# A gated transformer stack on one core: an own order of work for the join of the first two groups, and three smaller moves

**Profiler page.** How to read it: one execution, slowest core, us unless ns; L and a number is a source line. 1 busy time by engine, 2 the same in 40 slices (tenths; PEclk the granted TensorE clock), 3 DMA queues, 4 the chain that set the end, 5 groups by cost and what they waited for, 6 DMA issues and landing times.

```text
span 432.3 us, 9104 instructions
## 1 busy us (share of the span) xinstructions
PE 385.1 (89%) x3564; PEld 311.3 (72%) x3564; DVE 292.6 (68%) x923; ACT 227.6 (53%) x400; POOL 86.4 (20%) x178
## 2 busy tenths in 40 slices
PE   0699879589999999999999999999999999988786
PEld 0487668467787778877777778877877787756676
DVE  3734655457787968775878769667669685588654
ACT  2547341594666427766655257945664265235531
POOL 4874200404020023121200105040000231400100
PEclk9999899689999999999999999999999999999999
DMA  6811000200000000110000000000000000000000
GB/s 193 217 42 50 2 3 0 71 0 1 2 3 2 2 1 24 29 44 2 2 2 2 2 0 24 26 0 2 2 3 2 0 3 24 2 0 2 1 2 26
DMA packets 16722, 8.77 MB, mean 20 GB/s; under 512 B 4760, under 2 KB 16424, under 8 KB 16552
## 3 DMA queue, kind: packets, MB, share of 16 engines
q1 hardware_dynamic: 16680, 8.19, 6.9%
HBM read 7.14 MB, written 1.05 MB: 19 GB/s over the span
## 4 chain that ended last, share of the span: by engine, by line
PE 61%; DVE 17%; POOL 8%; ACT 6%; issue 5%; DMA 1%; SPq 0%; POOLq 0%; DVEq 0%
PE ps L1591 8%; PE ps L1251 7%; PE ps L1258 7%; PE ps L1255 6%; PE ps L1252 6%; PE ps L1342 5%; PE ps L1395 4%; PE ps L1371 4%; PE ps L1502 3%; DVE b_nrm L884 3%; PE ps L1483 3%; PE ps L1359 3%; ACT probs L1139 2%; POOL b_rs L699 2%; DVE xs L859 2%
## 5 line engine op out<-in xcount | busy, mean ns | idle before, releaser
L697 POOL TENSOR_TENSOR b_rs<-b_mv,eps 128x4 f32<-128x4 f32 (+1 forms) x13 | 2.6, 200 | 243.3 <-DVE b_mv L878 243.3
L1145 ACT COPY qT<-ps 128x512 f32<-128x512 f32 x32 | 18.7, 585 | 44.8 <-PE ps L1371 44.8
L836 DVE TENSOR_SCALAR probs<-probs 120x512 f32<-120x512 f32 x64 | 25.9, 424 | 23.3 <-ACT probs L1139 21.5
L1591 PE MATMUL ps<-down_w,hid 128*128 128x128 f32 x320 | 40.2, 278 | 0.0
L1591 PEld LDWEIGHTS ps<-down_w,hid 128*128 128x128 f32 x320 | 37.7, 191 | 1.7 <-issue 0.7
L1139 ACT ACTIVATE probs<-ps 120x512 f32<-120x512 f32 x64 | 33.2, 598 | 3.3 <-PE ps L1342 3.3
L1231 ACT ACTIVATE hid<-ps 128x512 f32<-128x512 f32 (+1 forms) x50 | 25.4, 512 | 15.4 <-PE ps L1255 13.6
L1371 PEld LDWEIGHTS ps<-probs,v 120*64 120x64 f32 x512 | 28.5, 139 | 6.9 <-issue 6.9
L1395 PE MATMUL ps<-wo_s,qT 128*128 128x128 f32 x256 | 32.0, 279 | 0.6 <-DVE qT L855 0.6
L1342 PE MATMUL ps<-qT,kT 64*120 64x128 f32 x512 | 32.2, 275 | 0.0
L1371 PE MATMUL ps<-probs,v 120*64 120x128 f32 x512 | 32.1, 279 | 0.0
(11 more groups left out here) (268 smaller groups left out, 930.2 us busy)
## 6 DMA issues: line engine op xcount, KB each, us to landing
c_in<-in_ctx_dram SPq DMA_DIRECT2D x8, 240.0 KB, 3.2
x_in<-in_x_dram SPq DMA_DIRECT2D x4, 256.0 KB, 2.6
kT<-in_L_xattn_Wkv_dram SPq DMA_DIRECT2D x1, 1024.0 KB, 8.6
hid<-in_L_ffn_w_dram SPq DMA_DIRECT2D x2, 512.0 KB, 5.1
out_dram<-xs SPq DMA_DIRECT2D x3, 256.0 KB, 2.3
kT<-in_L_xattn_Wq_dram SPq DMA_DIRECT2D x1, 512.0 KB, 6.5
wo_s<-in_L_xattn_Wo_dram SPq DMA_DIRECT2D x1, 512.0 KB, 7.0
hid<-in_L_ffn_sfc_dram SPq DMA_DIRECT2D x3, 128.0 KB, 4.8
```

What stands on the lines that cost most here:

```text
L836: dve.tensor_scalar(probs[:, c], probs[:, c], EXP_LOW, EXP_HIGH, ALU.max, ALU.min).then_inc(sems["p_ready"], 1)
L1591: last = pe.matmul(bank(name, t)[:, j * D:(j + 1) * D], hid[:, i, b * N:(b + 1) * N], down_w[:, i, :], start=(i == EB and j == 0), stop=(i ...
```

**Old kernel.**

- time, median of 3 runs: 434.08 us (432.41 to 434.56)
- the profiled execution: 434.07 us, span 432.3 us, granted clock 0.984
- TensorE busy: 385.1 us (89%), 3564 matmuls
- VectorE busy: 292.6 us (68%)
- ScalarE busy: 227.6 us (53%)
- GpSimd busy: 86.4 us (20%)
- chain that ended last: PE 61%, DVE 17%, POOL 8%, ACT 6%, issue 5%, DMA 1%

**Reference program.**

```python
# x (16, 128, 128), ctx (16, 120, 128); gates are scalars of the input
x = x + tanh(g_xattn[0]) * xattn0(_layernorm(x), ctx)   # 16 heads of 64, both sides normalized again, scores clipped to +-11
x = x + tanh(g_ffn[0])   * ffn0(_layernorm(x))          # s = x @ Win + bin; g = sum_h relu(s * W1 + b1) * W2 + b2; g @ Wout + bout
x = x + tanh(g_xattn[1]) * xattn1(_layernorm(x), ctx)   # 16 heads of 8, head h sees every 1st, 2nd, 4th or 8th key
x = x + tanh(g_ffn[1])   * moe(_layernorm(x))           # 16 experts of 64, top 2 by softmax, plus a shared gated layer of 256
```

**Modification.**

- The turn in which group 0 stands alone has its own list, `first_steps`: the late weights' steps 0 to 2 stand inside its four attention batches, and the normalization, turning and splitting of group 1's inputs stand at its end, beside group 0's output product.
- The next turn's head is a list of its own, `joint_steps`: group 0's residual, normalization, turning and hidden layer alternate with group 1's queries and keys. The g2 sum of group 0 is made on TensorE. VectorE empties the banks of group 1's queries 4 to 7 and of its keys 0 to 5.
- In every full turn, `b_mix` stands behind the next batch's `b_scores` and `b_shift`, directly ahead of `a_av`; `b_out1` stands one product and two spreads earlier.
- GpSimd's work in `a_x1` (a residual's bias) and `b_k1` (the key mask) waits until VectorE's scaling of that normalization is done.

```diff
@@ -276,10 +276,14 @@
         def in_tail(t):
             return t == G - 1
 
+        first_uses = [(name, k) for name, k in uses if name != "c3T"]
+        first_uses.insert(first_uses.index((("xT", 0), 4)) + 1, ("c3T", 4))
+        joint_uses = [("g2", 7), *uses]
+
         places = {}
         used = list(setup_uses)
         for turn in range(G + 1):
-            for name, k in (uses if turn < G else tail_uses):
+            for name, k in (first_uses if turn == 0 else joint_uses if turn == 1 else uses if turn < G else tail_uses):
                 t = turn if of_a(name) else turn - 1
                 if t >= 0:
                     places[(name, t)] = (k, used[k])
@@ -423,6 +427,9 @@
             yield from [("a_k", 0), ("a_k", 1), ("a_k", 2), ("b_down2",), ("b_ln3_stats",), ("a_k", 3), ("a_k", 4)]
             yield from [("b_k1",), ("b_ln3",), ("a_k", 5), ("a_k", 6), ("a_k", 7), ("b_v1", 0), ("b_turn3",), ("b_kmask",)]
             yield from [("b_v1", 1), ("b_v1", 2), ("b_q1",), ("b_v1", 3), ("b_scores", 0), ("a_v", 0), ("a_v_move", 0), ("b_shift", 0)]
+            yield from rest_of_turn()
+
+        def rest_of_turn():
             for b in range(GB):
                 yield ("a_scores", b)
                 if b == 0:
@@ -434,41 +441,85 @@
                     yield ("a_v", b + 1)
                 if b + 1 < GB:
                     yield ("a_v_move", b + 1)
-                if b == 0:
-                    yield ("a_late", 0)
-                yield from [("a_den", b), ("b_mix", b)]
+                yield ("a_den", b)
                 if b + 1 < GB:
                     yield from [("b_scores", b + 1), ("b_shift", b + 1)]
-                yield ("a_av", b)
+                yield from [("b_mix", b), ("a_av", b)]
                 if b + 1 == GB:
                     yield ("a_rden",)
                 if b < 3:
-                    yield [("n_norm_stats",), ("n_norm",), ("a_late_up2",)][b]
+                    yield from [[("n_norm_stats",)], [("n_norm",)], []][b]
                 if b + 1 < GB:
                     yield ("b_exp", b + 1)
             yield from end_steps()
 
+        def first_steps():
+
+            yield ("a_xb",)
+            for i in range(PAIRS):
+                yield ("a_q", i)
+            for i in range(PAIRS):
+                yield ("a_k", i)
+            yield from [("a_v", 0), ("a_v_move", 0)]
+            for b in range(GB):
+                yield ("a_scores", b)
+                yield from [("a_exp", b, c) for c in range(4)]
+                if b + 1 < GB:
+                    yield from [("a_v", b + 1), ("a_v_move", b + 1)]
+                yield ("a_den", b)
+                if b == 3:
+                    yield from [("a_rden",), ("n_norm",)]
+                if b < 3:
+                    yield ("a_late", b)
+                yield ("a_av", b)
+                if b == 1:
+                    yield ("n_norm_stats",)
+                if b == 2:
+                    yield ("a_late_up2",)
+            yield from [("a_spread", 0), ("a_spread", 1), ("a_spread", 2), ("a_spread", 3), ("a_wo", 0), ("a_wo", 1)]
+            yield from [("a_spread", 4), ("a_spread", 5), ("a_wo", 2), ("a_wo", 3), ("a_spread", 6), ("a_spread", 7), ("n_turn",)]
+            yield from [*[("a_wo", i) for i in range(4, PAIRS)], ("n_split",), ("a_late", 3)]
+
+        def joint_steps():
+
+            first, second, both = {"a": 0}, {"a": 1}, {"a": 1, "b": 0, "n": None}
+            yield first, [("a_x1",)]
+            yield second, [*[("a_q", i) for i in range(4)]]
+            yield first, [("a_ln2",)]
+            yield second, [("a_xb",), ("a_q", 4), ("a_q", 5), ("a_q", 6)]
+            yield first, [("a_turn2",), ("a_c3",), ("a_gather",)]
+            yield second, [("a_q", 7)]
+            yield first, [("a_s2",), *[("a_up2", j) for j in range(UNITS)]]
+            yield second, [("a_k", i) for i in range(4)]
+            yield both, [("b_g2", 0), ("b_g2", 1), ("a_k", 4), ("b_g2", 2), ("b_g2", 3), ("a_k", 5), ("b_down2",), ("b_ln3_stats",)]
+            yield both, [("a_k", 6), ("a_k", 7), ("b_k1",), ("b_ln3",), ("b_v1", 0), ("b_v1", 1), ("b_turn3",), ("b_kmask",)]
+            yield both, [("b_v1", 2), ("b_v1", 3), ("b_q1",), ("a_v", 0), ("a_v_move", 0), ("b_scores", 0), ("b_shift", 0)]
+
         def end_steps():
             yield from [("b_merge",), ("a_spread", 0), ("a_spread", 1), ("a_spread", 2), ("a_spread", 3), ("b_merge_turn",)]
-            yield from [("a_wo", 0), ("a_wo", 1), ("a_spread", 4), ("a_spread", 5), ("b_out1",), ("b_ln4_stats",), ("a_wo", 2)]
+            yield from [("a_wo", 0), ("b_out1",), ("a_wo", 1), ("a_spread", 4), ("b_ln4_stats",), ("a_spread", 5), ("a_wo", 2)]
             yield from [("a_wo", 3), ("a_spread", 6), ("a_spread", 7), ("b_ln4",), ("a_wo", 4), ("a_wo", 5), ("b_turn4",), ("a_wo", 6), ("a_wo", 7)]
             yield ("b_gate",)
             for i, name in enumerate(up4_order):
                 if i == 2:
                     yield from [("b_gate_turn",), ("b_gate_pick",)]
                 yield ("b_dT",) if name == "dT" else ("b_up4", name[1])
-            yield from [("a_x1",), ("b_bc", 0), ("b_scale", 0), ("b_scale", 1), ("a_c3",), ("a_gather",), ("n_turn",), ("a_late", 1), ("a_late", 2)]
+            yield from [("a_x1",), ("b_bc", 0), ("b_scale", 0), ("b_scale", 1), ("a_c3",), ("a_gather",), ("n_turn",)]
             yield from [("b_down4", EB + j) for j in range(SB)]
             yield from [("b_down4", 0), ("a_ln2",), ("b_scale", 2), ("b_scale", 3), ("b_down4", 1), ("a_turn2",), ("b_down4", 2), ("b_bc", 1)]
             yield from [("b_down4", 3), ("a_s2",), *[("a_up2", j) for j in range(UNITS)]]
             yield from [("b_scale", 4 + j) for j in range(4)]
             yield from [("b_down4", 4 + j) for j in range(4)]
-            yield from [("n_split",), ("a_late", 3), ("b_out",)]
-
-        K_ON_DVE = (3, 4)
+            yield from [("n_split",), ("b_out",)]
+
+        def sum_on_pe(t):
+            return t in (0, G - 1)
 
         def q_on_dve(t, i):
-            return t == 0 and i >= PAIRS // 2
+            return t <= 1 and i >= PAIRS // 2
+
+        def k_on_dve(t, i):
+            return i < 6 if t == 1 else i in (3, 4)
 
 
         def tail_steps():
@@ -504,20 +555,21 @@
 
             return [("b_dT", u) if name == "dT" else ("b_up4", name[1], u) for name in up4_order]
 
-        SETUP = ("a_setup", "a_weights", "a_late", "a_late_up2")
-
         def run(eng, pieces):
 
 
             def schedule(order, groups):
                 for name, *more in order:
                     t = groups[name[0]]
-                    if t is not None and name in pieces and not (name in SETUP and groups["b"] is not None):
+                    if t is not None and name in pieces:
                         pieces[name](t, *more)
 
             schedule([("n_norm_stats",), ("n_norm",), ("a_setup",), ("n_turn",), ("n_split",), ("a_weights",)], {"n": 0, "a": 0, "b": None})
-            schedule(steps(), {"n": 1, "a": 0, "b": None})
-            for t in range(G - 1):
+            schedule(first_steps(), {"n": 1, "a": 0})
+            for groups, order in joint_steps():
+                schedule(order, groups)
+            schedule(rest_of_turn(), {"n": 2, "a": 1, "b": 0})
+            for t in range(1, G - 1):
                 schedule(steps(), {"n": t + 2 if t + 2 < G else None, "a": t + 1, "b": t})
             schedule(tail_steps(), {"n": None, "a": None, "b": G - 1})
 
@@ -700,6 +752,7 @@
 
             def a_x1(t):
                 norm(t, 0)
+                wait(pool, "b_normed", t, 1)
                 wait_moved(pool, "wo", t)
                 pool.tensor_tensor(xbias[:], x1[:], group(bout_b), ALU.add).then_inc(sems["xbias_ready"], 1)
 
@@ -720,6 +773,7 @@
 
             def b_k1(t):
 
+                wait(pool, "b_normed", t, 2)
                 wait_moved(pool, "k1", t)
                 src = k1[:].rearrange("p (b s) -> p b s", b=GB)
                 kmask = kmask_of(t)
@@ -827,7 +881,7 @@
                     dve.tensor_copy(qT[:, i, :], bank(("q", i))).then_inc(moved_of(("q", i)), 1)
 
             def a_k(t, i):
-                if i in K_ON_DVE:
+                if k_on_dve(t, i):
                     wait_full(dve, ("k", i), t)
                     dve.tensor_copy(kT[:, i, :], bank(("k", i))[:, 0:ROWS]).then_inc(moved_of(("k", i)), 1)
 
@@ -903,7 +957,7 @@
                 if i == 0:
                     ins = dve.tensor_scalar(g2[:], hid2[i], fcol[:, 2, i:i + 1], b2col[:, 0:1], ALU.mult, ALU.add)
                 else:
-                    dve.wait_ge(sems["g2_step"], UNITS * t + i)
+                    dve.wait_ge(sems["g2_step"], UNITS * (t - 1) + i)
                     ins = dve.scalar_tensor_tensor(out=g2[:], in0=hid2[i], scalar=fcol[:, 2, i:i + 1], in1=g2[:],
                                                    op0=ALU.mult, op1=ALU.add)
                 ins.then_inc(sems["g2_step"], 1)
@@ -1125,7 +1179,7 @@
```

(6 more changed lines are left out.)

**Forecast.** TensorE was taken to set the pace, the chain's waits being mostly its own matmuls, except at the join. Sum: 434.1 - 7.4 (join) - 2.0 (waits) - 0.6 (mix) = 424 us; range 418.0 to 430.0.

**Effect.** Run time went down by 2.8%.

The kernel after takes 421.52 us (median of 4 runs, 420.93 to 421.77) against 433.85 us: a ratio of 0.9718, 95% interval 0.9691 to 0.9745, or 12.3 us. Its profiled execution has a span of 420.0 us against 432.3.

A forecast was written before the change was run, and what follows sets the result against it.

The forecast's parts named there:

- the join of the first two groups: Between first attention and second group: -10.3 idle and low clock, -2.7 transposes, +3.6 g2 sum, +2.0 holes, giving -7.4 us.
- the first attention: Late transposes moved here use the 2.68 us TensorE idles while VectorE's clipping stands behind load-waiting statistics: zero net.
- GpSimd's waits: Second group-b normalization's scaling, 1.71 us beside GpSimd's mask work, loses 0.58 us, four times, nearly all on chain: -2.0 us.
- the new places of mix and of an output product: Exchanging mix with the next scores starts each last softmax a microsecond earlier, where TensorE is nearly full: -0.6 us.
- idle time and low clock of 73 to 92 us: In the join, TensorE's 7.1 us idle plus 3.2 us from low granted clock; the change should give back 10.3 us.
- The g2 sum on TensorE: In the join, the first g2 sum moves from VectorE to TensorE, costing 3.58 us as in the last group.
- the holes left: In the join, 2 us were left for holes that the serial chain still makes.
- the late transposes: Moved from the join into the first attention: some 2.7 us leave the join, filling freed TensorE time there.
- The low clock: In the join's last two stretches before 92 us, granted clock 0.58 and 0.68 costs 3.2 us, which the change gives back.

**Why the prediction was right in its total and wrong in its parts.**

The forecast was 424.0 us with a range of 418 to 430, that is -10; the kernel went from 433.85 to 421.52 us, -12.3. Direction and range hold. It had four terms: the join of the first two groups -7.4 us, the first attention 0, GpSimd's waits -2.0, the new places of mix and of an output product -0.6. Of the three that were not zero none came out at its size.

**Main cause.** Some 9.7 of the 12.3 us need GpSimd's two waits, which hold a residual's bias addition and the key mask back until VectorE's scaling of that normalization is done. With everything else of the change in place and only those waits left out, the kernel took 431.26 us instead of 421.52. Beside GpSimd's full-width additions VectorE's scalings stretched. One scaling of 128x128 took at most 1307 ns without the waits, and 347 ns with them. All 48 scalings, min/median/max in ns, without the waits:

```profile
L936 DVE TENSOR_SCALAR b_nrm<-xs,b_mv,b_rs x48: 333/350/1307, 79.2 to 408.8; 128x128 f32<-128x128 f32 x48
```

With them, in the kernel after:

```profile
L938 DVE TENSOR_SCALAR b_nrm<-xs,b_mv,b_rs x48: 336/341/347, 77.1 to 397.5; 128x128 f32<-128x128 f32 x48
```

GpSimd's additions took 1.26 to 1.29 us each. The longest scaling grew by 0.96 us, most of one addition, which is what waiting for the other engine's instruction would give; that it waited and did not run at a lower rate is argued from this size, not measured apart. The Trainium skill, SBUF — State Buffer, section Who interferes with whom, describes such a wait: VectorE and GpSimd share one port pair as an exclusive lock, held for the whole instruction by whichever came first; the 1307 ns agree.

**The join: forecast -7.4 us.** The join runs from group 0's residual to group 1's first denominator product. The forecast took its idle time and low clock of 73 to 92 us (10.3 us) as something that the new order gives back by itself, and counted the waits apart. The first part of that failed. With the new orders of the first turns alone this stretch took 39.84 us; before it was 40.62; with the waits alone it was 40.59. With both it is 34.47 us. Neither part gives a microsecond, both together give 6.15: an interaction, which a sum of separate terms can't hold. These are single executions, and the low clock falls differently in each, so the size is rough; the medians of whole kernels say the same, as everything but the waits gave 3.1 us, the waits alone 4.1, and both 12.3. The new order puts two of GpSimd's additions, not one, beside the first scaling (3.03 us instead of 2.01), and each such hole leaves TensorE idle long enough that the granted clock falls in the next stretch (0.73 behind the first, 0.76 behind the second). Idle matmuls in those holes, with the waits still out, held the clock at 1.00 and gave back 2.8 us of the 5.4 that the missing waits cost in the join; the rest is the scalings' own length. The g2 sum on TensorE cost 2 x 1.87 = 3.74 us, near the 3.58 that was forecast, and the holes left are 4.1 us instead of the 2.0 allowed (some 1.1 of them stood around the second normalization before, too). Which part of the new orders the join's gain comes from (the interleaving, the late weights moved ahead, the g2 sum, VectorE's copies) was not tried.

**The first attention: forecast 0.** The residual came 0.7 us later than before. TensorE's stall of 2.68 us behind the statistics is gone and the late transposes fill that time, as forecast, but the normalization of group 1 (2.0 us on the chain) now stands between group 0's reciprocal and its output product. The size of the 0.7 us means little: the residual came at 71.26, 72.85 and 72.86 us in the three profiled executions with the old first turn, and at 73.09 to 75.73 us in the five with the new one.

**The low clock: counted at 3.2 us.** It was read from busy time and granted clock alone, without asking which of the slow matmuls the chain waits for. With seventeen idle matmuls in the old join the clock was 1.00 where it had been 0.58, and the slow matmuls of the chain there gave back 1.2 us. But TensorE then ran at 0.71 and 0.79 behind them, where queries and keys lost 2.5 us, and the median stayed at 434.17 us. The Trainium skill, TensorE: Matmul & The Clock Gate, section HAM oscillation — how this bites in real kernels, describes that pattern: work that follows a long enough wait starts on the slow clock; in the kernel without the waits, the granted 0.73 in a fully busy stretch behind one with 1.47 busy us of 5 agrees. Whether the old order would have given the 3.2 us at the full clock stays open: one execution of those ten was granted 1.0 throughout and took 431.0 us.

**The waits in the repeated turns and the tail: forecast -2.0 us, measured -3.8.** From the end of the join to the end of the span the kernel took 315.71 us without the waits and 311.96 with them; with the old places of mix and output product it took 318.87 and 315.0. (Added to the kernel before by themselves, the waits gave 2.4 us there, in an execution whose clock fell in the tail.) The forecast took only the scaling of the second normalization (0.58 us, four times, which holds: 1.71 to 1.12 us). It missed that the context's split and the first scaling, which stand beside GpSimd's addition and gather, were stretched too. In the last full turn before:

```profile
354.19 1.64 DVE L751 TENSOR_TENSOR c_lo<-c_f,c_hi 128x480 fp32r<-128x480 f32 x1 [0.31 <-ACT c_hi L1171]
355.76 1.49 DVE L884 TENSOR_SCALAR b_nrm<-xs,b_mv,b_rs 128x128 f32<-128x128 f32 x4
```

And after:

```profile
343.74 0.66 DVE L805 TENSOR_TENSOR c_lo<-c_f,c_hi 128x480 fp32r<-128x480 f32 x1 [0.31 <-ACT c_hi L1225]
344.31 1.11 DVE L938 TENSOR_SCALAR b_nrm<-xs,b_mv,b_rs 128x128 f32<-128x128 f32 x4
```

Together 3.13 us became 1.77. There TensorE had nothing else and idled 0.78 us for the scaling; after, it does not.

**Mix and the output product: forecast -0.6 us, measured -3.2** (3.0 in the traces). With both put back the kernel took 424.76 us. The forecast looked only at the last softmax. It missed that the order also changes what the average products (the first attention's weighted sums of values) cost. They take 1.75 us instead of 1.90 where mix (the same sums of the second attention) now stands directly ahead of them: in three of the four batches of a full turn, nine in all; ahead of the fourth it stood before, too. One batch after, in the chain (L1556 is mix, L1537 the second attention's scores, L1425 the average products):

```profile
118.14 0.96 PE ps L1537 x4
119.09 1.02 PE ps L1556 x16
120.12 1.75 PE ps L1425 x32
```

The same batch before (L1502 is mix, L1483 the scores, L1371 the average products):

```profile
123.86 1.02 PE ps L1502 x16
124.88 0.95 PE ps L1483 x4
125.83 1.90 PE ps L1371 x32
```

Mix and scores take the same in both. 9 x 0.15 = 1.35 us at most, and 0.9 us counting only the two batches per turn in which the chain runs over these products in both orders. The rest, some 2 us, is in the three stretches from there to the gate, where the chain runs over VectorE and ScalarE, through the last softmax. Why the 0.15 us goes is only argued: mix and average products both fill 64 columns of the array, scores 128, so one change of shape is gone. The Trainium skill, TensorEngine Tiling (Array Packing), section Key Properties, says that a change of tiling mode drains TensorE; no run here measures that by itself. How the gain divides between mix and output product was not tried.

So the total was near for a reason that does not flatter it: up to the end of the join 7.4 us were forecast and 5.4 came, and of the two small terms 2.6 were forecast and 6.9 came. The errors had opposite signs, and that is luck.

**What to carry to other kernels.**

Where two engines slow each other, price the wait that parts them by every instruction that overlaps, not by the one that caught the eye: here a wait on GpSimd, which is idle 80% of the span, was worth more than the new order beside it. When a new order packs a serial stretch, look at which instructions of other engines it now lays side by side; in this join two changes that looked separate gave under a microsecond each alone and 6.15 us together. Read a low granted clock as a follow-up of idle time: ask which of the slow matmuls the chain waits for, and expect that filling one hole may only move it. Where executions of one kernel differ by 5 us with the granted clock, do not price a stage from a single trace.

**What the hardware showed that was not expected.**

- Beside a GpSimd addition a scaling from SBUF to SBUF grew from 347 to at most 1307 ns, and a subtraction with two inputs in SBUF from 0.66 to 1.64 us. A subtraction of 128x512 that has one input in PSUM was not touched: it took 0.69 us beside an addition of 1.27 us, in the kernel after without the waits (0.69 us in the kernel after, too):

```profile
103.41 1.27 POOL L787 TENSOR_TENSOR xbias<-xs,bo_b 128x512 f32<-128x512 f32 x1
...
104.10 0.69 DVE L803 TENSOR_TENSOR xt_lo<-ps,xt_hi 128x512 fp32r<-128x512 f32 x1 [0.58 <-ACT xt_hi L1203]
```

- Seventeen idle matmuls moved the low clock of the old join to the stretches behind them and changed the median time by nothing that can be measured (0.9987); four to seven in each hole of the new join without the waits gave 2.7 us by the medians.
- The same 32 average products take 1.90 or 1.75 us by what stands ahead of them.
